# An audio tower on one core: where VectorE does the token norm and the leaving rows' norm among the head pairs

**Profiler page.** One profiled execution on the slowest core, in us unless ns is written; L12 is line 12 of the kernel. 1 busy time (PEld: TensorE's weight loads), 2 busy tenths in 40 slices (PEclk: granted clock), 3 DMA queues, 4 the chain that ended last, 5 costly groups with the idle time before them and its releaser, 6 DMA issues. The chain is left out here.

```text
span 997.4 us, 23128 instructions
## 1 busy us (share of the span) xinstructions
PE 927.0 (93%) x6194; PEld 769.9 (77%) x6195; DVE 701.9 (70%) x2386; ACT 500.8 (50%) x1449; POOL 226.2 (23%) x214
## 2 busy tenths in 40 slices
PE   3899999999999999999999999952999999999996
PEld 2777877787887887887877777742888888888885
DVE  4677688778677778778868867645766666766764
ACT  3466667566657666666656676521322232222321
POOL 3435123132232224222223223211001001011011
PEclk9899999999999999999999999985999999999998
DMA  8057445255335444435434535567838477881110
GB/s 283 24 168 258 154 161 192 62 164 183 95 127 184 124 134 140 148 117 163 157 95 149 167 95 166 182 255 301 316 128 317 185 297 283 315 331 47 39 35 6
DMA packets 73785, 168.31 MB, mean 169 GB/s; under 512 B 11435, under 2 KB 33714, under 8 KB 70648
## 3 DMA queue, kind: packets, MB, share of 16 engines
q1 hardware_dynamic: 56448, 146.15, 42.1%
q0 software_dynamic: 8064, 13.26, 4.4%
q10 hardware_dynamic: 9208, 8.21, 2.8%
HBM read 104.00 MB, written 64.55 MB: 169 GB/s over the span
## 5 line engine op out<-in xcount | busy, mean ns | idle before, releaser
L623 ACT ACTIVATE probs<-probs,nmax 125x125 f32<-125x125 f32 (+2 forms) x384 | 188.2, 496 | 16.6 <-DVE nmax L873 16.6
L517 POOL TENSOR_TENSOR raw<-raw,raw_hi 128x512 fp32r<-128x512 f32 x96 | 121.4, 1286 | 268.2 <-DVE nmax L873 268.2
L679 ACT ACTIVATE sg<-gs 128x512 f32<-128x512 f32 x62 | 39.2, 632 | 198.6 <-DVE gs L1090 198.6
L884 DVE TENSOR_SCALAR probs<-probs,rinv 125x125 f32<-125x125 f32 (+2 forms) x384 | 111.4, 347 | 4.5
L579 ACT ACTIVATE aT_hi<-pv 128x375 fp32r<-128x375 f32 x64 | 31.0, 485 | 166.2 <-PE pv L1285 166.2
L1134 PE MATMUL aux<-nT_hi,wq_hi 128*128 128x376 f32 x256 | 97.4, 380 | 1.5 <-DVE nT_lo L772 1.5
L1285 PE MATMUL pv<-probsT,vv 125*64 125x375 f32 (+2 forms) x768 | 95.5, 382 | 1.2 <-ACT probsT L579 1.2
L1134 PE MATMUL aux<-ew,actT_hi 128*128 x496 | 95.7, 291 | 0.4 <-DVE ys L1102 0.4
L566 POOL DMA_INDIRECT out_rows<-yo,ids x31 | 30.2, 974 | 281.5 <-DVE yo L1109 272.7
L1285 PEld LDWEIGHTS pv<-probsT,vv 125*64 125x64 f32 x768 | 49.8, 136 | 52.2 <-issue 41.3
L1134 PE MATMUL aux<-nT_hi,wq_lo 128*128 128x376 f32 x256 | 86.2, 337 | 0.0
(11 more groups left out here) (212 smaller groups left out, 2471.9 us busy)
## 6 DMA issues: line engine op xcount, KB each, us to landing
raw<-in_w SPq DMA_DIRECT2D x96, 256.0 KB, 3.8
expert_w_hi<-raw_hi SPq DMA_DIRECT2D x96, 256.0 KB, 2.7
expert_w_lo<-raw SPq DMA_DIRECT2D x96, 256.0 KB, 3.1
ew<-expert_w_hi SPq DMA_DIRECT2D x8, 3072.0 KB, 11.6
ew<-expert_w_lo SPq DMA_DIRECT2D x8, 3072.0 KB, 10.4
ew<-in_b SPq DMA_DIRECT2D x8, 1024.0 KB, 4.7
xT_in<-in_xT SPq DMA_DIRECT2D x8, 750.0 KB, 5.3
hs<-token_rows ACTq DMA_DIRECT2D x31, 130.0 KB, 2.3
```

Of the source, the lines that this page charges most:

```text
L517: pool.tensor_tensor(raw[:, i, :].bitcast(F32R), raw[:, i, :], raw_hi[:, i, :].bitcast(F32), ALU.subtract).then_inc(chunk_lo_made, 1)
L623: last = nc.scalar.activation(s, s, ACT.Exp, bias=nmax[:, h % 4, t:t + 1], scale=-1.0, accum_out=rsum[:, h % 4, t:t + 1])
L679: nc.scalar.activation(sg[:, j, :], gs[:, j, :], ACT.Sigmoid).then_inc(gated, 1)
L884: last = V.tensor_scalar(s, s, rinv[:, h % 4, t:t + 1], None, ALU.mult)
```

**Old kernel.**

- time, median of 3 (lowest to highest): 1001.26 us (999.16 to 1004.11)
- the profiled execution: time, span: 999.1 us, 997.4 us
- TensorE (PE) busy: 927.0 us, 93% of the span
- VectorE (DVE) busy: 701.9 us, 70%
- ScalarE (ACT) busy: 500.8 us, 50%
- GpSimd (POOL) busy: 226.2 us, 23%
- mean granted TensorE clock: 0.977

**Task.**

```python
x = jnp.einsum('btki,oik->bto', xb, conv_w) + conv_b + xb.mean(axis=2)
mu = x.mean(axis=-1, keepdims=True)
var = jnp.mean(jnp.square(x - mu), axis=-1, keepdims=True)
h = (x - mu) * jax.lax.rsqrt(var + EPS) * ln_gamma + ln_beta       # the token norm
h = h + attention(_layernorm(h), W_qkv, W_out)                     # 16 heads of 64, causal
h = h + experts(_layernorm(h), router_w, router_b, w1, b1, w2, b2) # the best of 8 experts
```

**Patch.** The function that made the token norm of the next batch, at the end of pair 3, is cut into two. `centre`, the subtraction of the mean and the product with gamma (three instructions), is done at the end of pair 2, behind the statistics that it needs. `scale`, the product with rstd and the addition of beta (three instructions), stays at the end of pair 3. The normalising of the leaving rows of the batch before (three instructions), which stood at the end of pair 3 ahead of the token norm, goes into the middle of pair 4, behind the division of the first head. Number, shape and operands of the instructions are the same. TensorE transposes the leaving rows (`nT2`) at the end of pair 4.

```diff
--- before.py
+++ after.py
@@ -817,12 +817,16 @@
                                            ALU.subtract, ALU.mult)
                 return last
 
-            def affine_norm(bb):
-
+            def centre(bb):
+
+                ve.wait_ge(aggr_made[0], nth(bb, NT, NT - 1))
                 for t in range(NT):
                     last = V.scalar_tensor_tensor(out=z[:, t, :], in0=u[:, t, :], scalar=mv[:, 0, t, 0:1],
                                                   in1=gam[0:TP, :], op0=ALU.subtract, op1=ALU.mult)
                 last.then_inc(normed, 1)
+
+            def scale(bb):
+
                 ve.wait_ge(normed, nth(bb, 2, 0))
                 ve.wait_ge(rstd_made, nth(bb, 2, 0))
                 for t in range(NT):
@@ -907,6 +911,10 @@
                         probs_T(2 * pp, pb)
                     if 0 in rels:
                         divide(2 * p, b)
+                    if p == 4 and -1 in rels:
+
+                        ve.wait_ge(rstd_out, nth(b - 1, 1, 0))
+                        normalise(rowbuf, lambda t: rowbuf[:, t, D:2 * D], 2).then_inc(normed_out, 1)
                     if p == 7 and -1 in rels:
                         place_rows(b - 1)
                     if p == 7 and 0 not in rels and 1 in rels:
@@ -922,16 +930,13 @@
 
                     if p == 2 and -1 in rels:
                         norm_stats(2, b - 1, stats_out, nth(b - 1, NT, NT - 1), veps_out)
-                    if p == 3 and -1 in rels:
-
-                        ve.wait_ge(rstd_out, nth(b - 1, 1, 0))
-                        normalise(rowbuf, lambda t: rowbuf[:, t, D:2 * D], 2).then_inc(normed_out, 1)
                     if p == 2 and 1 in rels:
                         norm_stats(0, b + 1, stats_made, nth(b + 1, 2 * NT, NT - 1), veps_made)
+                        centre(b + 1)
                         if 0 not in rels:
                             low_halves(range(2, 3))
                     if p == 3 and 1 in rels:
-                        affine_norm(b + 1)
+                        scale(b + 1)
                     if p == 5 and 1 in rels:
                         ve.wait_ge(rstd_made, nth(b + 1, 2, 1))
                         normalise(n1, lambda t: h1[:, bass.ds(((b + 1) % 2) * (NT * D) + t * D, D)], 1)\
```

**Effect.** Faster: a run takes 0.68% less time than it did.

The changed kernel takes 995.07 us (median of 5, 992.43 to 996.55) against 1001.74 us (median of 5) for the kernel before: ratio 0.9932, 95% interval 0.9915 to 0.9949, so it is 0.7% faster. The profiled execution took 992.43 us with a span of 990.6 us, 6.8 us less than before; the mean granted TensorE clock is 0.976 against 0.977, and the number of instructions is the same.

What follows compares the result with a forecast made beforehand. The prediction took TensorE to bound the attention batches. 1.23 us gained in pair 4 less 0.71 us lost in pair 3 gives 0.52 us per batch, 3.1 us over six batches: 998.2 us, range 994.0 to 1002.0.

Steps and rivals of the forecast that it cites:

- its three terms: Per batch 1.23 us gained in pair 4 and 0.71 us lost in pair 3, counted over six batches.
- Pair 4 gains; the masks there are late: Pair 4: its mask starts late, behind the norm block; both TensorE idles, 1.23 us per batch, were to disappear.
- TensorE's two idle entries: Pair 4: 0.77 us before the transposes and 0.46 us at the next scores, from ScalarE's late copy.
- Pair 3 loses, because the centring delays its masks: Pair 3: the 1.26 us centring moves the mask later, so the next scores come 0.71 us later.
- The first and last batches do not change: First and last batches: they have only part of the block, so only six batches gain, 3.1 us.
- The normalising fits where VectorE would wait in the middle of pair 4: Middle of pair 4: the leaving rows' normalising goes where VectorE would otherwise be waiting for TensorE.
- The forecast of a loss: Pairs 3 and 4: full 1.26 us delay, transposes held about 1 us; 1007 us; slower by over 0.5%: 0.08.

**Why the prediction was right in its mechanism and too small in its sum.**

The prediction said 998.2 us, 3.1 us less than before, with 0.66 on "within 0.5%" and 0.26 on "faster by over 0.5%". The kernel became 0.7% faster (ratio 0.9932, 0.9915 to 0.9949), a gain of 6.7 us and so more than twice the forecast; the time, 995.07 us, lies inside the range of 994.0 to 1002.0, but the likeliest class was the wrong one. The way the gain comes about was forecast rightly; its three terms were off, all in the same direction, so the agreement owes nothing to errors that cancel.

**The main cause.** The changed kernel is faster because ScalarE's work in pair 4 starts 1.54 us earlier in each of six batches, against 0.54 us lost in pair 3. In the kernel before, the norm work at the end of pair 3 (3.65 us on VectorE, from 382.75 to 386.40) let the masks of pair 4 start late:

```profile
382.75 1.05 DVE L816 TENSOR_SCALAR rowbuf<-rowbuf,mv,rstd 125x256 f32<-125x256 f32 x3
```

ScalarE's exponentials wait for these row maxima, and the scores of pair 5 wait until ScalarE has also copied the second block of transposed probabilities. From the first exponential to the next scores this chain, in which ScalarE has no idle entry, took 5.54 to 5.57 us in the inner batches: in the batch shown 4.92 to 10.47 us into pair 4 before, 3.38 to 8.93 after, 3.96 to 9.52 with the normalising moved alone, and 4.28 to 9.84 in pair 3 after. (In pair 3 before, where the exponentials start at 3.38 us, 5.91 us pass up to the next scores; TensorE shows no wait there and works up to the next scores, so the chain does not set that pair's 9.29 us.) The change starts the chain of pair 4 1.54 us earlier, and pair 4 became 1.55 us shorter. ScalarE's timeline of the kernel before, in pair 4 (scores at 382.60 and 393.07):

```profile
385.61 0.48 ACT L579 ACTIVATE aT_hi<-pv 128x375 fp32r<-128x375 f32 x1 [1.79 <-PE pv L1285]
387.52 0.40 ACT L623 ACTIVATE probs<-probs,nmax 125x125 f32<-125x125 f32 x1 [1.43 <-DVE nmax L873]
...
392.55 0.47 ACT L579 ACTIVATE probsT<-sB 125x375 f32<-125x375 f32 x1
```

and of the changed kernel (scores at 379.54 and 388.47):

```profile
382.54 0.49 ACT L579 ACTIVATE aT_hi<-pv 128x375 fp32r<-128x375 f32 x1 [1.99 <-PE pv L1290]
382.92 0.39 ACT L623 ACTIVATE probs<-probs,nmax 125x125 f32<-125x125 f32 x1
...
387.93 0.49 ACT L579 ACTIVATE probsT<-sB 125x375 f32<-125x375 f32 x1
```

Before, ScalarE stood idle for 1.43 us in front of the exponential, waiting for VectorE. After, the exponential follows ScalarE's attention copy at once, and this copy waits for TensorE's product with the values. The mask no longer decides: with the normalising back at the end of pair 3 the mask starts 0.8 us later than in the changed kernel, and pair 4 still lasts 8.94 us. That this chain bounds pair 4 after the change was shown by moving a 0.63 us copy of ScalarE out of it: pair 4 fell from 8.93 to 8.65 us with nothing moved on the other engines.

Point by point:

- *Pair 4 gains; the masks there are late.* Right, but sized 1.23 us where it was 1.55, the largest error (6 x 0.32 = 1.9 us). The step that failed took TensorE's two idle entries, 0.77 and 0.46 us, as the whole loss. The second did not vanish (it is 0.38 us after), and more had been lost than the merged rows show. The first transposes start 0.92 us earlier in the pair where the idle entry said 0.77, and their group is 0.10 us shorter; the transposes of the leaving rows took 1.24 us as a group before and 0.80 after; the wait at the next scores is 0.08 us shorter. Together this is 1.54 us, the whole difference in the batch shown. Of the 10.47 us of pair 4 before, TensorE counts as busy 9.20, of the 8.93 after 8.55, for the same instructions at a granted clock of 1.00 in both: idle time fell by 0.89 us and time counted as busy by 0.65. TensorE's weight loads in the kernel before show waits for ScalarE's late copies inside the group that transposes the leaving rows:

```profile
391.70 0.20 PEld L1221 LDWEIGHTS aux<-ident,rowbuf 125*128 125x128 f32 x2 [0.18 <-ACT kk L579]
392.19 0.20 PEld L1221 LDWEIGHTS aux<-ident,rowbuf 125*128 125x128 f32 x2 [0.28 <-ACT vv L579]
```

  In the changed kernel the six loads are one row without a wait:

```profile
387.18 0.68 PEld L1226 LDWEIGHTS aux<-ident,rowbuf 125*128 125x128 f32 x6
```

- *Pair 3 loses, because the centring delays its masks.* Right, 0.54 us where 0.71 was forecast (6 x 0.17 = 1.0 us). The lags used were good: 1.15 us from mask to transposes (forecast 1.14) and 6.69 from mask to the next scores (forecast 6.67). But the mask moved from 2.07 to 3.15 us into the pair, by 1.08 us and not by the 1.26 us of the centring: the three instructions started 0.17 us earlier than the mask had. With the centring in a gap of VectorE in the middle of pair 3 the loss was gone (9.29 us) and the kernel took 993.46 us.
- *The first and last batches do not change.* Wrong for the first: its pair 4 fell from 9.54 to 9.13 us. There the block had no leaving rows and TensorE's transposes did not wait, but ScalarE's exponentials did (3.79 us into the pair before, 3.39 after). The last batch did not change (9.13 and 9.14 us).
- *The normalising fits where VectorE would wait in the middle of pair 4.* Right: 1.05 us went into a gap there, and VectorE still waited 0.57 us behind it. It was not needed, though: the token norm cut in two, with the normalising left at the end of pair 3, gave 995.89 us, and the normalising moved to pair 4, with the token norm left whole, 996.99 us, against 995.07 us for both. From first to last scores these are 6.4, 5.9 and 6.6 us gained: either move takes most of the delay off pair 4, and the two gains do not add.
- *The forecast of a loss,* 1 us per batch because the centring delays pair 3 by its full length and the normalising holds up the transposes of pair 4, did not occur: pair 3 lost 0.54 us, and pair 4 gained.

With the measured sizes the sum is 6 x (1.55 - 0.54) + 0.41 = 6.5 us, against 6.7 us between the medians.

The Trainium skill (Perfetto Trace Analysis, section Optimization Strategy) advises to take the busiest engine's gaps and to find what releases each. This trace agrees: the gap of 0.77 us at the transposes led to the late row maxima. Added up, though, the gaps were no measure of the loss here: they came to 1.23 us, and pair 4 became 1.55 us shorter.

**What to carry to other kernels.**

Price a late instruction by the chain that it starts, up to the next point where the bounding engine must wait (here 5.55 us from the first exponential to the next scores), and shift that chain to its next limit; the idle entries of the bounding engine, 1.23 us here, were only part of the 1.55 us that came back, because merged rows hid short waits. Work that an engine does between two urgent instructions costs nothing up to a limit: 1.05 us more in front of pair 4's masks cost nothing once 1.26 us had been taken away, so two moves that cure the same delay must not be added. Put moved work into a place where its engine waits for the bounding engine anyway: the same centring cost 0.54 us per batch at the end of pair 2 and nothing in the middle of pair 3. The Trainium skill (Perfetto Trace Analysis, section Optimizing Scalar/DVE Operations) says that breaking up instructions on an engine that is not saturated may help where it makes others wait; here, on an engine 70% busy, cutting a group of six instructions in two gave 1.00 us per batch by itself. The instructions stayed whole, so no run shows what smaller ones would give.

**What the runs showed of the hardware.**

Nothing unexpected of the engines themselves. In the first and last batches pair 4 lasts 9.13 us where it lasts 8.93 us in the inner batches, though ScalarE's exponentials and probability copies lie at the same places in it within 0.03 us; from the end of ScalarE's second copy to the next scores 0.25 us pass there and 0.05 us in the inner batches. What causes these 0.2 us was not tried.
